# Undivided softmax exponentials, turned in TensorE's transposing mode, with the row sums added on the diagonal by VectorE

**Profiler page.** One profiled execution on the slowest core, in us unless ns is written; L12 is line 12 of the kernel. 1 busy time (PEld: TensorE's weight loads), 2 busy tenths in 40 slices (PEclk: granted clock), 3 DMA queues, 4 the chain that ended last, 5 costly groups with the idle time before them and its releaser, 6 DMA issues.

```text
span 1319.8 us, 25017 instructions
## 1 busy us (share of the span) xinstructions
PE 1268.2 (96%) x8496; PEld 889.8 (67%) x8496; DVE 1069.4 (81%) x3242; ACT 1063.9 (81%) x1735; POOL 868.0 (66%) x1153
## 2 busy tenths in 40 slices
PE   5899999989999999999999999999999999999996
PEld 5567667656766767676666767767676676766664
DVE  6778888887887978888878887888888878778755
ACT  3677887877888978878888888788978887787884
POOL 2456766766776767666676766676766666666773
PEclk9799999999999999999999999999999999999998
DMA  8221211303224131231413114033220412120143
GB/s 283 34 56 33 37 49 33 79 17 72 61 45 97 33 73 40 43 80 17 82 44 73 37 25 101 17 73 69 59 55 17 73 33 33 33 57 18 41 88 104
DMA packets 177678, 76.27 MB, mean 58 GB/s; under 512 B 146128, under 2 KB 173840, under 8 KB 177552
## 3 DMA queue, kind: packets, MB, share of 16 engines
q1 hardware_dynamic: 177552, 74.69, 25.6%
HBM read 32.72 MB, written 8.39 MB: 31 GB/s over the span
## 4 chain that ended last, share of the span: by engine, by line
PE 61%; DVE 14%; ACT 14%; issue 5%; POOL 4%; DMA 1%; SPq 1%; ACTq 0%; POOLq 0%; DVEq 0%
PE ps_h L1053 24%; PE ps_f L1066 23%; PE ps_a L1108 5%; ACT ps_h L693 3%; DVE act_lo L837 3%; DVE dots_junk L869 3%; ACT y L742 3%; PE ps_t L1091 2%; PE ps_a L1153 2%; ACT L693 2%; ACT L737 1%; PE ps_a L1121 1%; DVE stats L887 1%; ACT act_hi L697 1%; PE ps_t L1136 1%
## 5 line engine op out<-in xcount | busy, mean ns | idle before, releaser
L1053 PE MATMUL ps_h<-ht,w_hi 128*128 128x512 f16 x1536 | 459.2, 381 | 19.6 <-DVE act_lo L837 13.2
L1066 PE MATMUL ps_f<-w_hi,act_hi 128*128 128x256 f16 x1536 | 419.0, 273 | 0.3 <-DVE y L895 0.3
L1066 PE MATMUL ps_f<-w_lo,act_hi 128*128 128x256 f16 x1536 | 418.9, 273 | 0.0
L1066 PE MATMUL ps_f<-w_hi,act_lo 128*128 128x256 f16 x1536 | 418.8, 273 | 0.0
L693 ACT ACTIVATE ps_h<-ps_h,b_f 128x512 f32<-128x512 f32 x384 | 251.6, 655 | 181.6 <-PE ps_h L1053 180.4
L837 DVE SCALAR_TENSOR_TENSOR act_lo<-ps_h,act_hi 128x512 f16<-128x512 f32 x384 | 258.9, 684 | 133.2 <-ACT act_hi L697 132.4
L1053 PE MATMUL ps_h<-ht,w_lo 128*128 128x512 f16 x768 | 292.1, 380 | 0.0
L543 POOL TENSOR_TENSOR rstd<-var,half 128x4 f32<-128x4 f32 x128 | 150.9, 1179 | 183.6 <-DVE neg_mean L852 176.9
L697 ACT ACTIVATE act_hi<-ps_h 128x512 f16<-128x512 f32 x384 | 229.3, 597 | 12.1
L1053 PEld LDWEIGHTS ps_h<-ht,w_hi 128*128 128x128 f16 x1536 | 148.1, 98 | 133.8 <-issue 12.2
L1066 PEld LDWEIGHTS ps_f<-w_lo,act_hi 128*128 128x128 f16 x1536 | 150.4, 98 | 53.3 <-issue 0.3
(11 more groups left out here) (106 smaller groups left out, 2054.6 us busy)
## 6 DMA issues: line engine op xcount, KB each, us to landing
x_in<-in_x SPq DMA_DIRECT2D x16, 512.0 KB, 4.6
stage<-in_x SPq DMA_DIRECT2D x16, 512.0 KB, 4.3
out<-stage SPq DMA_DIRECT2D x32, 256.0 KB, 2.2
stage<-in_w SPq DMA_DIRECT2D x6, 1024.0 KB, 7.9
adjt_in<-in_adj_t SPq DMA_DIRECT2D x32, 128.0 KB, 2.9
adj_in<-in_adj SPq DMA_DIRECT2D x16, 128.0 KB, 2.6
attn_r<-in_attn_w SPq DMA_DIRECT2D x1, 768.0 KB, 5.5
ht<-h_hi SPq DMA_TRANSPOSE x48, 3.1
```

The costliest lines, as they stand in the source:

```text
L1053: mm = nc.tensor.matmul(ps_h[(v.j * C + c) % HELD][:, :], a[:, v.p, k, c * P:(c + 1) * P], ht[v.j % 2][:, b, :, k, :], start=(k == 0 and n ...
L1066: mm = nc.tensor.matmul(ps_f[r // 2][:, r % 2, :], a[:, c % RING, r * P:(r + 1) * P], b[:, v.p, c, :], start=(c == 0 and r % 2 == 0 and n ...
```

**Timings so far.**

- time, median of 3 runs: 1322.13 us (1318.33 to 1322.56)
- the profiled execution: 1321.6 us, span 1319.8 us
- TensorE products, busy: 1268.2 us, 96% of the span
- VectorE, busy: 1069.4 us, 81%
- ScalarE, busy: 1063.9 us, 81%
- GpSimd, busy: 868.0 us, 66%
- granted TensorE clock, mean: 0.988
- chain that ended last: TensorE 61%, VectorE 14%, ScalarE 14%, issue 5%

**Task.**

```python
mask = adjacency_matrix.astype(jnp.float32) + jnp.eye(n, dtype=jnp.float32) > 0
for l in range(attn_w.shape[0]):          # 3 layers, d = 256
    si = x @ attn_w[l, :d]
    sj = x @ attn_w[l, d:]
    scores = si[:, :, None] + sj[:, None, :] + attn_b[l]
    scores = jnp.where(scores >= 0, scores, 0.2 * scores)
    scores = jnp.where(mask, scores, -jnp.inf)
    attn = jax.nn.softmax(scores, axis=-1)
    agg = jnp.einsum('bij,bjd->bid', attn, x)
    h = layernorm(x + agg, g1[l], beta1[l])
    ff = jax.nn.gelu(h @ W1[l] + b1[l], approximate=False) @ W2[l] + b2[l]
    x = layernorm(h + ff, g2[l], beta2[l])
```

**Patch.** The exponentials are no longer divided by their row sum. TensorE turns them with `transpose` in place of products with the identity, and the f16 identity product ahead of them is gone. In place of ScalarE's copy, VectorE writes `pt` by four operations out of PSUM that add `row_sum` times the identity, in step 0 of the slot behind the first tile of the dot products. The mixed rows are then the old ones times the row sum. So the epsilon of the layernorm is multiplied by the sum squared, which VectorE computes in step 6, where reciprocal and division stood.

```diff
@@ scalar
-                    if c == 0 and w.there():
-                        act.wait_ge(p_turned, w.done(1, 1))
-                        wait(act, mixed, w.done(2))
-                        nc.scalar.activation(pt[:, :, :].rearrange("p r i -> p (r i)"), ps_t[:, :], ACT.Copy).then_inc(pt_ready, 1)
...
-                        wait(act, normed, s.done(1))
+                        wait(act, sum_ready, s.done(1))
@@ vector
+            def add_sums(w):
+                if w.there():
+                    dve.wait_ge(p_turned, w.done(1, 1))
+                    dve.wait_ge(sum_ready, w.done(1, 1))
+                    wait(dve, mixed, w.done(2))
+                    for r in range(R):
+                        nc.vector.scalar_tensor_tensor(out=pt[:, r, :], in0=ident[:, :], scalar=row_sum[:, r:r + 1],
+                                                       in1=ps_t[:, r * P:(r + 1) * P], op0=ALU.mult, op1=ALU.add).then_inc(pt_ready, 1)
...
+                            if c == 0 and r == 0:
+                                add_sums(w)
+                    if c == 0 and not s.there():
+                        add_sums(w)
...
                         dve.wait_ge(exp_ready, s.done(2, 2))
+                        wait(dve, pt_ready, s.done(R))
+                        wait(dve, u_var, s.done(2))
+                        wait(dve, u_eps_ready, s.done(1))
                         nc.vector.tensor_reduce(row_sum[:, :], expd[:, :, :], AX_X, ALU.add).then_inc(sum_ready, 1)
                         dve.wait_ge(sum_ready, s.done(1, 1))
-                        nc.vector.reciprocal(inv_sum[:, :], row_sum[:, :]).then_inc(inv_ready, 1)
-                        dve.wait_ge(inv_ready, s.done(1, 1))
-                        nc.vector.tensor_tensor(expd[:, :, :], expd[:, :, :], inv_sum[:, :].unsqueeze(2).to_broadcast([P, R, P]),
-                                                ALU.mult).then_inc(normed, 1)
+                        nc.vector.scalar_tensor_tensor(out=u_eps[:, :], in0=row_sum[:, :], scalar=EPS * SA ** 2, in1=row_sum[:, :],
+                                                       op0=ALU.mult, op1=ALU.mult).then_inc(u_eps_ready, 1)
...
-                        aggregate(LN_U, u_mv, w.done(R, R), u_var, eps=EPS * SA ** 2)
+                        for r in range(R):
+                            nc.vector.bn_aggr(mv[:, LN_U, r, :], stats[:, LN_U, r, :]).then_inc(u_mv, 1)
+                        dve.wait_ge(u_mv, w.done(R, R))
+                        dve.wait_ge(u_eps_ready, w.done(1, 1))
+                        nc.vector.tensor_tensor(var[:, LN_U, :], mv[:, LN_U, :, 1], u_eps[:, :], ALU.add).then_inc(u_var, 1)
+                        nc.vector.tensor_scalar(neg_mean[:, LN_U, :], mv[:, LN_U, :, 0], -1.0, None, ALU.mult).then_inc(u_var, 1)
@@ tensor
-                        pe.wait_ge(normed, w.done(1, 1))
-                        nc.tensor.matmul(ps_t[:, :], ident_h[:, :], ident_h[:, :].unsqueeze(1).to_broadcast([P, R, P]), start=True, stop=False,
-                                         skip_group_check=True)
+                        pe.wait_ge(exp_ready, w.done(2, 2))
+                        wait(pe, scored, w.done(R))
                         for r in range(R):
-                            mm = nc.tensor.matmul(ps_t[:, r * P:(r + 1) * P], expd[:, r, :], ident[:, :], start=False, stop=(r == R - 1),
-                                                  skip_group_check=True)
+                            mm = nc.tensor.transpose(ps_t[:, r * P:(r + 1) * P], expd[:, r, :], ident[:, :])
                         mm.then_inc(p_turned, 1)
```

More of the change, by code:

```diff
@@ L168, in gnn_block @@
         ident = sb("ident", [P, P])
-        ident_h = sb("ident_h", [P, P], F16)
         ln_sp = sb("ln_sp", [P, 1])
@@ L194, in gnn_block @@
         row_sum = sb("row_sum", [P, R])
-        inv_sum = sb("inv_sum", [P, R])
+        u_eps = sb("u_eps", [P, R])
         pt = sb("pt", [P, R, P])
@@ L283, in gnn_block @@
         sum_ready = sem("sum_ready")
-        inv_ready = sem("inv_ready")
-        normed = sem("normed")
+        u_eps_ready = sem("u_eps_ready")
         p_turned = sem("p_turned")
@@ L332, in gnn_block @@
         result_ready = sem("result_ready")
-        MASK_STEPS = 7
+        MASK_STEPS = 6
         SIGNS = {3: {(0, 2): range(0, 2), (0, 6): range(2, 4), (0, 7): range(4, 5), (1, 2): range(5, 6), (1, 6): range(6, 7), (2, 1): range(7, 8)},
@@ L523, in _ @@
             nc.gpsimd.memset(ident[:, :], 0.0)
-            nc.gpsimd.memset(ident_h[:, :], 0.0)
             nc.gpsimd.memset(wl_eye[:, :, :], 0.0)
@@ L535, in _ @@
             mark(ident[:, :], [[-1, P]], 0).then_inc(masks, 1)
-            mark(ident_h[:, :], [[-1, P]], 0).then_inc(masks, 1)
             mark(wl_eye[:, 0, :], [[-1, D]], 0).then_inc(masks, 1)
@@ L1085, in body @@
                     if c == 0 and w.there():
-                        pe.wait_ge(normed, w.done(1, 1))
-                        nc.tensor.matmul(ps_t[:, :], ident_h[:, :], ident_h[:, :].unsqueeze(1).to_broadcast([P, R, P]), start=True, stop=False,
-                                         skip_group_check=True)
+                        pe.wait_ge(exp_ready, w.done(2, 2))
+                        wait(pe, scored, w.done(R))
                         for r in range(R):
-                            mm = nc.tensor.matmul(ps_t[:, r * P:(r + 1) * P], expd[:, r, :], ident[:, :], start=False, stop=(r == R - 1),
-                                                  skip_group_check=True)
+                            mm = nc.tensor.transpose(ps_t[:, r * P:(r + 1) * P], expd[:, r, :], ident[:, :])
                         mm.then_inc(p_turned, 1)
                     if c == 1 and w.there():
-                        pe.wait_ge(pt_ready, w.done(1, 1))
+                        pe.wait_ge(pt_ready, w.done(R, R))
                         if w.p == 0:
@@ L1133, in body @@
                         pe.wait_ge(diag_ready, s.done(1, 1))
-                        wait(pe, pt_ready, upto(w, 1))
+                        wait(pe, pt_ready, upto(w, R))
                         wait(pe, scored, s.done(R))
```

**Outcome.** Slower: a run takes 0.51% more time than it did.

The changed kernel takes 1326.51 us (median of 6 runs, 1325.97 to 1330.11) against 1320.66 us of the kernel before (6 runs on the same chips). The ratio is 1.0051, with a 95% interval of 1.0039 to 1.0063: half a per cent slower. The profiled execution was the slowest of the six, 1330.11 us, with a span of 1328.3 us. The forecast was 1296 us.

The account below looks back on a forecast made before the run. TensorE was taken to bound the kernel where the change acts. From 1322 us, minus 10.6 for the identity product, minus 24 for the tiles, plus 8 given back for VectorE, came about 1296 us, range 1284 to 1313.

Parts of the forecast that it names:

- TensorE bounds the kernel; what leaves its queue shortens the time: TensorE, busy 98.48 of 100 us: what leaves its queue shortens the time, unless something it waits for comes later.
- The size of the saving on TensorE: TensorE's turning: 10.6 us saved by dropping the identity product in 48 slots, 24 us by faster tiles (bounds 0 and 32).
- VectorE's load stays level, but moves from step 6 to step 0: VectorE loses a 1.02 us product and the reciprocal, gains four adds (1.2 us) and 0.2 us for the epsilon.
- 8 us given back: In busier slots VectorE will be later and a faster TensorE meets it more often: 8 us added to the time.
- Adds from 669.3 to 670.5 still come in time: VectorE's adds in one slot of the timeline before: done before the mixing product starts at 671.75.
- The strongest way to the other side: Step 0: VectorE, blocked until the turn, delays low parts and mixed rows over 0.7 us in most slots; about 1330 us.
- The chance for slower: Whole kernel slower by over 0.3%: chance 0.07.

**Why the prediction was wrong.**

The kernel became 5.9 us slower (1326.51 against 1320.66 us) mainly because of VectorE's four adds of 0.34 us in step 0 of each slot. There they stand ahead of a chain that in many slots was already as long as TensorE's queue. With ScalarE's copy kept and no such operations on VectorE, the changed kernel took 1305.46 us. So the adds on VectorE, in place of that copy, cost 21.1 us, where the forecast gave back 8. The turning, made alone in the kernel before, gives 15.3 us, where the forecast had 34.6. Both steps failed, and together they make 5.8 of the 5.9 us.

That the adds' place is what costs was tried with four operations of about that size whose result nobody reads: put in step 0 of the kernel of 1305.46 us they cost 22.9 us, put in step 6 they cost 0.5 us. A second cause is smaller but decides the sign: in two slots `pt` came late, as the adds stood in VectorE's queue behind preparations of weights. With these moved behind the adds the kernel took 1318.27 us, 0.1% below the 1319.97 us of the kernel before that ran beside it. So the adds' own time takes back nearly the whole saving, and the late `pt` makes a loss of it.

A slot is measured below from one turning to the next, in 47 intervals counted from 0.

**"TensorE bounds the kernel; what leaves its queue shortens the time."** This step failed. TensorE was busy for 98.48 of 100 us, but a busy share tells what the engine does, not how far the next chain lies behind. The forecast took 34.6 us out of TensorE (10.6 for the identity product, 24 for the tiles) and counted all of it as saved time. TensorE was in fact spared 0.66 us a slot, 31 us in 47. With the turning alone changed, only 21 of the 47 intervals fell by that, and the gain was 15.3 us. In the others a chain of other engines was as long as TensorE's queue: in 16 it waited for a low part from VectorE, in ten for ScalarE's copy alone. Interval 6 went from 24.13 to 24.06 us, with TensorE then waiting 0.46 us for a low part where it had not waited before.

**The size of the saving on TensorE, 0.22 us for the identity product and 0.10 us a tile.** Right within a tenth. The f16 identity product held it for 0.22 us and is gone. A tile took 0.11 us against the estimated 0.10, and 0.22 before. The Trainium skill, "TensorE: Matmul & The Clock Gate", in Terms, says that transposing mode is four times faster for fp32; here a tile became twice as fast as the product it replaces.

**"VectorE's load stays level, but moves from step 6 to step 0", with 8 us given back.** The load was right, busy 1061.2 us against 1069.4. That a level load is nearly harmless was wrong: no row stood behind the 8 us, and the adds cost 21.1. The removed reciprocal and division had lain in step 6, in front of a low part for which VectorE waits for ScalarE anyway: taking them out changed nothing (1305.46 us without them, against 1304.66 us for the kernel before with the turning alone changed). The adds went where VectorE's queue sets everything behind it: with four unread operations there, the statistics of `y`, GpSimd's shift, ScalarE's normalization and its high part, and the next low part all came about 1.06 us later in interval 6, and TensorE waited for that low part 1.45 us instead of 0.45. In the changed kernel seven early intervals (3 to 9) and eight later ones are longer than before the change by 0.8 to 1.3 us each. The work moved from free time to time that counts.

**"Adds from 669.3 to 670.5 still come in time."** The timing was read from one quiet slot and held in such slots. In two slots it was badly off: `pt` stood in VectorE's queue behind preparations of weights, and interval 1 grew by 7.1 us, interval 10 by 2.8 us. With those preparations behind the adds the same kernel took 1318.27 us, 8.2 us less. Of the 2.8 us in interval 10 only 1.0 is the late `pt`, as 1.8 stay with ScalarE's copy and unread operations. In eight other intervals (11 to 14, 17, 18, 36, 46) VectorE's `pt` was the better one: there TensorE had waited for ScalarE's copy, and they are 5.5 us shorter together than in the kernel with ScalarE's copy and no added operations. That `pt` waits in VectorE's queue is not what lengthened intervals 3 to 9: with `pt` from ScalarE and the unread operations they still took 25.1 to 25.4 us.

**The strongest way to the other side.** It said that VectorE delays the low parts and the mixed rows in most slots, for about 1330 us. The direction and place were right: the low parts came late, though in 15 of 47 intervals and not in most. The reason given, VectorE blocked until the tile is turned, was not. In the changed kernel VectorE stood still for it 7.5 us in all, and without that wait the unread operations still gave 1327.07 us. The chance for slower, 7%, was too small. The test would have been to follow one low part's chain back through a slot of the kernel before: in interval 6 VectorE has one idle stretch of 0.40 us from the turning to the statistics of `y`, and 1.71 us of idle time behind the division in step 6.

**What to carry to other kernels.**

When work moves within an in-order engine, level total load is no evidence: find where in its cycle the engine waits for others, and where others wait for it. Work in the first kind of place is free (134 us for 0.5 us here), in the second it is paid in full. And before a saving on the busiest engine is counted, look for a second chain: follow the last operand of a slot's products back through the other engines, and see how long that chain is. Small waits of the busiest engine are a sign (20 for low parts here, 13.2 us in all), but their absence is none: interval 6 had no such wait, and still gave only 0.07 of the 0.66 us.

**What was not expected of the hardware.**

An fp32 tile of 128 columns turned in transposing mode holds TensorE for 0.11 us, a quarter of 0.44 us for four, against 0.22 us for the product with an identity.

The four unread VectorE operations, reading constants in SBUF and writing SBUF, took 398 ns each in step 0 and 758 ns in step 6. The traces show what ran beside them. With no GpSimd operation beside them they took 340 ns in step 0 (132 of 192) and 346 ns in step 6 (18). Beside GpSimd's operations of 128x256 on SBUF they took about 800 ns on average, and most in step 6 stood beside one. The changed kernel's adds, which read one operand from PSUM, took 337 ns beside the same GpSimd operations (34 of them). No run took GpSimd's work away to prove it. So a stand-in for an operation must read from the same memories, or it can cost more than what it stands for.
